# Four projection pieces ahead of each tile's scores, a rotation on VectorE, and exchange transfers from two engines

**Profile.** The page is one execution under the profiler, slowest core; times in us unless marked ns, Lnnn a source line. Parts: engine busy times, 40 slices in busy tenths (PEclk is TensorE's granted clock), DMA queues, the critical chain, the costliest instruction groups (busy, mean ns, idle before and its releaser), DMA issues.

```text
span 627.1 us, 12913 instructions
## 1 busy us (share of the span) xinstructions
PE 590.5 (94%) x4144; PEld 503.2 (80%) x4144; DVE 467.3 (75%) x815; ACT 372.1 (59%) x866; POOL 404.9 (65%) x404
## 2 busy tenths in 40 slices
PE   5999999999999989598999699899999999999997
PEld 5788888888888879598989588688888888888884
DVE  5599999999999887974557455475777777777773
ACT  4677777777777625385665676654444444444441
POOL 4577675767676744758567870086777777777940
PEclk9999999999999999698999899899999999999999
DMA  7111212121212005243323120017955556555401
GB/s 239 43 52 51 75 50 75 50 75 50 75 50 75 1 1 132 53 102 102 69 68 68 35 67 2 0 51 164 205 141 132 133 146 151 146 135 133 121 1 67
DMA packets 40526, 53.15 MB, mean 85 GB/s; under 512 B 7601, under 2 KB 29617, under 8 KB 40497
## 3 DMA queue, kind: packets, MB, share of 16 engines
q1 hardware_dynamic: 40496, 52.78, 32.5%
HBM read 43.06 MB, written 1.31 MB: 71 GB/s over the span
## 4 chain that ended last, share of the span: by engine, by line
PE 74%; POOL 12%; issue 7%; ACT 3%; DVE 2%; DMA 1%; SPq 0%; DVEq 0%; POOLq 0%
PE ps L1258 19%; PE ps L1260 18%; PE ps L1259 18%; POOL qkT L498 6%; PE ps L1323 5%; PE ps L1311 5%; POOL sw L494 5%; PE ps L1338 5%; PE ps L1468 1%; POOL resid L505 1%; PE ps L1479 1%; ACT probs L607 1%; POOL qkT L494 1%; DMA resid<-in_x 1%; PE ps L1530 0%
## 5 line engine op out<-in xcount | busy, mean ns | idle before, releaser
L509 POOL TENSOR_TENSOR w_hi<-w_raw,ones 128x256 fp32r<-128x256 f32 x80 | 76.0, 949 | 73.8 <-PE ps L1260 73.8
L1136 DVE TENSOR_TENSOR wqkv_lo<-tq,wqkv_hi 128x512 fp32r<-128x512 f32 x80 | 71.8, 935 | 62.1 <-ACT wqkv_hi L797 62.1
L797 ACT ACTIVATE wqkv_hi<-tq 128x512 fp32r<-128x512 f32 x80 | 46.6, 625 | 76.4 <-PE ps L1260 73.8
L511 POOL TENSOR_TENSOR w_lo<-w_raw,w_hi 128x256 fp32r<-128x256 f32 x80 | 84.3, 1054 | 6.3
L430 POOL TENSOR_TENSOR probs<-probs,rsum 128x512 f32<-128x512 f32 x32 | 49.4, 1545 | 53.2 <-DVE rsum L918 53.2
L1200 DVE TENSOR_TENSOR tq<-tq,cwb 128x512 f32<-128x512 f32 x64 | 71.9, 1161 | 0.8 <-ACT tq L788 0.6
L788 ACT ACTIVATE tq<-ps,hbias 128x512 f32<-128x512 f32 x72 | 49.6, 689 | 33.5 <-PE ps L1260 32.8
L902 DVE SCALAR_TENSOR_TENSOR cT_lo<-c_raw,nclT,cT_hi 128x256 fp32r<-128x256 f32 x64 | 65.6, 1063 | 1.2 <-ACT cT_hi L587 1.1
L1258 PE MATMUL ps<-xT_hi,w_hi 128*128 128x512 f32 x160 | 64.1, 401 | 1.9 <-ACT tq L788 1.0
L1260 PE MATMUL ps<-xT_hi,w_lo 128*128 128x512 f32 x160 | 64.0, 400 | 0.0
L1259 PE MATMUL ps<-xT_lo,w_hi 128*128 128x512 f32 x160 | 63.6, 398 | 0.0
(11 more groups left out here) (211 smaller groups left out, 1723.3 us busy)
## 6 DMA issues: line engine op xcount, KB each, us to landing
cwb<-cw_scratch SPq DMA_DIRECT2D x64, 256.0 KB, 3.9
c_raw<-in_keys_t SPq DMA_DIRECT2D x32, 256.0 KB, 2.6
w_raw<-in_L_ffn_w SPq DMA_DIRECT2D x64, 128.0 KB, 3.3
sw<-tq SPq DMA_DIRECT2D x56, 128.0 KB, 2.3
wraw<-in_L_attn_qkv_w SPq DMA_DIRECT2D x24, 128.0 KB, 2.4
w_raw<-in_L_ffn_sw SPq DMA_DIRECT2D x16, 128.0 KB, 2.5
resid<-in_x SPq DMA_DIRECT2D x2, 512.0 KB, 5.1
wraw<-in_L_attn_out_w SPq DMA_DIRECT2D x8, 128.0 KB, 2.6
```

Source lines behind the costliest of these rows:

```text
L509: nc.gpsimd.tensor_tensor(hi, raw, one, ALU.mult).then_inc(s["ffn_hi_ready"], 1)
L511: return nc.gpsimd.tensor_tensor(lo, raw, f32(hi), ALU.subtract)
L1136: nc.vector.tensor_tensor(h_lo[par][:, cols], hid[par][:, cols], f32(h_hi[par][:, cols]), ALU.subtract)\
```

**Old kernel.**

| | before |
|---|---|
| median of 3 runs | 626.87 us (626.68 to 629.14) |
| profiled execution | 628.84 us, span 627.1 us |
| PE busy | 590.5 us (94%) |
| DVE, ACT, POOL busy | 467.3, 372.1, 404.9 us |
| self-attention stage | about 232 to 370 us of the span |
| sw<-tq exchange, issue to landing | 2.3 us median |

**Computes.**

```python
x = x + cross_attention(layernorm(x), ctx)          # 16 heads of 16
x = x + self_attention(layernorm(x))                # 16 heads of 64, rotary
x = x + experts(layernorm(x))                       # top 8 of 64, and 2 shared

# the self-attention
qkv = x @ qkv_w + qkv_b
q, k = rope(q, k)      # r0 = t0*cos - t1*sin ; r1 = t1*cos + t0*sin, on pairs of channels
attn = softmax(q @ k.T / sqrt(64))
out = (attn @ v) @ out_w + out_b
```

**Change tried.** ScalarE and TensorE take all four pieces of a tile ahead of its scores. TensorE also projects the second tile's values ahead of the first scores, and the first scores wait for both tiles' value copies. VectorE rotates the last piece of each four, after the maximum of the scores, and takes the mixed values' low halves ahead of that maximum. Two of the four exchange transfers of two pieces are issued by ScalarE. Two transposes at the head of the expert stage go behind one hidden half.

```diff
-DVE_PIECES = (1, 3, 5, 7)
+DVE_PIECES = (1, 3, 5, 7, 11, 15, 19, 23, 27, 31)
 # SyncE, swap(n)
-                for i in range(BT):
+                for i in range(BT // 2):
 # GpSimd
-                for n in range(HP + 4 * t, HP + 4 * t + 4):
+                for n in range(HP + 4 * t, HP + 4 * t + 3):
                     rotate(n)
 # ScalarE, piece(n)
                 ins.then_inc(s["tq_ready"], 1)
+                if n % 2:
+                    slot = slot - 1
+                    act.wait_ge(s["tq_ready"], n + 1)
+                    if n >= HP:
+                        for done in rot_done[slot:slot + 2]:
+                            act.wait_ge(done, 1 if n < HP + SLOTS else n // SLOTS)
+                    for i in range(BT // 2, BT):
+                        to, of = i * S, (i ^ 1) * S
+                        target = qkT[1][to:to + S, n - 1:n + 1] if SLOTS <= n < HP else sw[to:to + S, slot:slot + 2]
+                        act.dma_start(target, tq[of:of + S, slot:slot + 2]).then_inc(sw_in[slot // 2], 16)
 # ScalarE, tile_step(t)
-                if t < TT - 2:
-                    piece(HP + 4 * t)
-                    piece(HP + 4 * t + 1)
+                for n in range(HP + 4 * t, HP + 4 * t + 4):
+                    piece(n)
                 if t == 0:
                     norm_std(4, TT)
+                    for i in range(VC):
+                        tile_values(1, 1, i)
                 if t == TT - 3:
                     norm_std(0, TT // 2)
                 own_scores(t)
-                if t < TT - 2:
-                    piece(HP + 4 * t + 2)
-                    piece(HP + 4 * t + 3)
-                exps(t)
                 if t > 0:
                     mixed_hi(t - 1)
+                exps(t)
                 if t in (1, 3):
                     tile_hi((t + 3) // 2)
-                for i in range(VC):
-                    tile_values(t + 1, (t + 1) % 2, i)
+                if t > 0:
+                    for i in range(VC):
+                        tile_values(t + 1, (t + 1) % 2, i)
                 diagonal(t)
 # VectorE, tile_step(t)
-                rope(HP + 4 * t)
-                rope(HP + 4 * t + 1)
+                for n in range(HP + 4 * t, HP + 4 * t + 4):
+                    rope(n)
...
-                below_max(t)
-                if t < TT - 2:
-                    rope(HP + 4 * t + 2)
-                    rope(HP + 4 * t + 3)
                 if t > 0:
                     mixed_lo(t - 1)
+                below_max(t)
+                rotate(HP + 4 * t + 3)
...
 # TensorE, project_values(t)
+                elif t == 1:
+                    pe.wait_ge(s["va_ready"], VC)
 # TensorE, head_scores(t)
-                pe.wait_ge(s["va_ready"], (t + 1) * VC)
+                if t > 0:
+                    pe.wait_ge(s["sc_ready"], t)
+                pe.wait_ge(s["va_ready"], max(t + 1, 2) * VC)
 # TensorE, tile_step(t)
-                if t < TT - 2:
-                    project(HP + 4 * t)
-                    project(HP + 4 * t + 1)
+                for n in range(HP + 4 * t, HP + 4 * t + 4):
+                    project(n)
+                if t == 0:
+                    project_values(1)
                 head_scores(t)
-                if t < TT - 2:
-                    project(HP + 4 * t + 2)
-                    project(HP + 4 * t + 3)
                 if t > 0:
                     head_mix(t - 1)
-                if t in (1, 3):
-                    tile_t((t + 3) // 2)
-                project_values(t + 1)
-                if t > 0:
+                    if t in (1, 3):
+                        tile_t((t + 3) // 2)
+                    project_values(t + 1)
                     head_out(t - 1)
 # TensorE, head of the expert stage
-            stream_t(4)
-            stream_t(5)
             pe.wait_ge(s["silu_done"], 2)
             pe.wait_ge(s["w1_ready"], 4)
             hidden_half(1, 3, 0)
+            stream_t(4)
+            stream_t(5)
```

More of the change, by code:

```diff
@@ L1053, in add_out, with tile_step @@
                 nc.vector.tensor_tensor(row, ps[:, bank, 0:D], row, ALU.add).then_inc(s["x2_ready"], 1)
-            def tile_step(t, meanwhile=None):
-                rope(HP + 4 * t)
-                rope(HP + 4 * t + 1)
+            def tile_step(t):
+                for n in range(HP + 4 * t, HP + 4 * t + 4):
+                    rope(n)
                 if t == 0:
@@ L1061, in tile_step @@
                     norm_stats(0, TT // 2, s["x2_ready"], lambda t: t + 1)
-                    nc.vector.scalar_tensor_tensor(nmr[:], mv[:, 0:TT // 2, 0], -1.0, rstd[:, 0:TT // 2], ALU.mult, ALU.mult)                      .then_inc(s["nmr_ready"], 1)
+                    nc.vector.scalar_tensor_tensor(nmr[:], mv[:, 0:TT // 2, 0], -1.0, rstd[:, 0:TT // 2], ALU.mult, ALU.mult)\
+                      .then_inc(s["nmr_ready"], 1)
                 if t + 4 < TT:
                     tile_norm(t + 4)
-                below_max(t)
-                if t < TT - 2:
-                    rope(HP + 4 * t + 2)
-                    rope(HP + 4 * t + 3)
                 if t > 0:
                     mixed_lo(t - 1)
-                probabilities(t, (lambda: tile_lo((t + 3) // 2)) if t in (1, 3) else meanwhile)
-                if t > 0 and not meanwhile:
+                below_max(t)
+                rotate(HP + 4 * t + 3)
+                probabilities(t, (lambda: tile_lo((t + 3) // 2)) if t in (1, 3) else None)
+                if t > 0:
                     add_out(t - 1)
```

**Effect.** New time over old: 1.0373, so slower.

The changed kernel takes 651.44 us (median of 4 runs, 649.29 to 652.29) against 627.47 us for the kernel before: a ratio of 1.0373, with a 95% interval of 1.0339 to 1.0408. It is 24 us slower.

A forecast was written before the change was run, and what follows sets the result against it. ScalarE's program-order loop was taken to become the limit. About 8 us for four periods plus 6 us at the start, less about 6 us at the end, sum to +8 us: 634 us, range 621 to 643 us.

The forecast's parts named there:

- The rotation waits go nearly completely: Self-attention, TensorE: waits for rotated queries and keys, 6.7 us before the first scores and 7.8 us before three later, nearly vanish.
- ScalarE's loop is 19.1 us against 17.0 us, and costs about 8 us in four periods: ScalarE per tile: 12.4 us copies to diagonal, 3.1 evictions, 2.6 issues, 1 rotation; 19.1 against 17.0 us, four periods about 8.
- The pieces and issues: ScalarE between diagonal and next score copies: four piece evictions 3.1 us, four transfer issues at SyncE's 0.64 us 2.6 us.
- VectorE's rotation was put at 1 us: VectorE's rotation, between maximum and probabilities, adds an estimated 1 us to ScalarE's loop.
- The 12.4 us from the start of the score copies to the end of the diagonal: ScalarE stretch read from the earlier profile, 343.82 to 356.23 us, taken as the base of the 19.1 us loop.
- The start loses 6 us: First scores wait for the second tile's value copies, behind the last four tiles' norm on ScalarE: an estimated 6 us lost.
- The end gives back 6 us: End of the stage: the last long rotation wait, 4.3 us, and a lowered clock behind it give back about 6 us.
- the sum of +8 us: Whole kernel: about 8 us for four periods, 6 us lost at the start, about 6 us given back at the end.
- The way named to the other side: If an issue hardly occupies ScalarE, loop about 16.5 us, most of 14.5 us rotation waits gained, 615 us; chance faster 0.2.

**Why the direction was right and the size was not.**

The forecast was 634 us, slower, by ScalarE's program becoming the limit. The change measured 651.4 us against 627.5 us, so the direction held, and the size was a third of what came.

**The main cause.** The new order puts everything that ScalarE does for a tile into one serial loop: score copies, mixed values, exponentials, diagonal, four pieces. Between them ScalarE waits for VectorE; the waits for TensorE's scores that were its slack before (12.1 us from 260 to 380 us) are gone but for the first tile (4.1 us). Two additions stand inside that loop: four transfer issues on ScalarE, and VectorE's rotation, which the diagonal waits for. The chain that ended last now runs through VectorE, ScalarE and its issues (12%, 9% and 2% of the span), and no longer through GpSimd (12% before, 0% after). With both additions taken out and the order kept, the kernel took 634.4 us, so they carry 17.1 of the 24 us. The distance of one tile's score copies from the next is 17.6 us without them and 20.7 us with both; before the change it was 17.2 us. Each was also put back alone: the issues gave 643.2 us (+8.8) and the rotation 644.7 us (+10.4), in sum 2 us more than both together. The rest is the late start: with the norm of the last four tiles moved out of the way of the first tile as well, the kernel with the new order took 626.9 us, 7.5 us less than with the order alone, and as long as the kernel before. The kernel before also has that norm ahead of its first score copies, and moving it there was not tried.

**"The rotation waits go nearly completely": it held, and saved no time by itself.** TensorE's 6.7 and 7.8 us of waits for rotated pieces are gone from the trace of the changed kernel. But even in the kernel without the additions and the late start the time is 626.9 us: in its trace, from 228 to 372 us, new waits for ScalarE's score copies (6.0 us) and for VectorE (5.7 us for cosine parts, 4.4 us for low halves) stand in their place.

**"ScalarE's loop is 19.1 us against 17.0 us, and costs about 8 us in four periods": this step failed, by half.** The loop is 20.7 us in three of the four periods and 23.4 us in the last, and the four cost 16.2 us (85.5 against 69.3 us). The pieces and issues were sized well: 5.7 us forecast, 5.93 us from 299.82 to 305.75 in the changed kernel. Three terms were not:

- VectorE's rotation was put at 1 us, an estimate that names no row. In the second to the fifth tile, beside GpSimd, its two operations take 2.9 to 3.5 us (1.78 and 1.11 in the second). The diagonal's wait for the transposed probabilities grew from at most 2.5 us with the order alone to 3.6 to 4.2 us, and the stretch from the score copies to the end of the diagonal by a mean of 1.9 us (second to fifth tile) when the rotation was added to the order alone, and of 1.5 us when it was added to the order with the issues. It also holds up the low halves of the next two tiles' input, for which TensorE's next pieces wait. The trace before already had the price: there VectorE rotates four of the first eight pieces beside GpSimd, and the first of them took 3.24 us:

```profile
245.38 1.58 DVE L1014 TENSOR_TENSOR sw<-sw,rope_sin 128x512 f32<-128x512 f32 x1
247.00 1.66 DVE L1017 TENSOR_TENSOR qkT<-qkT,sw 128x512 f32<-128x512 f32 x1
```

- The 12.4 us from the start of the score copies to the end of the diagonal already hold two of the four piece copies (1.57 us at 346.22), so the sum counts them twice. Against this, the step that puts the mixed values' copies ahead of the maximum of the scores (1.09 us on ScalarE and 1.29 us on VectorE) was put at nothing. With the order alone this stretch holds no piece and took 12.0 to 14.2 us from the second tile to the fifth. That 12.4 us came near it is luck.
- The last of the four periods holds the norm of the first four tiles, ahead of the score copies. It is 23.4 us long (347.22 to 370.66), 17.8 us before the change. The forecast took all four as equal. With the order alone this period is 20.5 us, so part of it belongs to the order.

**"The start loses 6 us": the mechanism was right, the term too small.** The first scores waited for the second tile's value copies, which stood behind the norm, and started at 265.04 us instead of 258.25; the first score copies started 6.2 us late (268.86 against 262.70). The second tile's started 10.7 us late, since issues and rotation lengthen the first turn too. Of that, 6.4 us remain with the order alone, and moving the norm gave 7.5 us back.

**"The end gives back 6 us": nearly.** From the sixth tile's score copies to the first expert activation it took 34.3 us instead of 38.7, 4.5 us less. The seventh tile's scores waited 1.0 us instead of 4.35 and took 2.06 us instead of 3.79; in the six microseconds with that long wait (356 to 362 us) the granted clock before was 0.50 of full speed. Of the 16 us that the sum of +8 us lacks, the four periods make 8, the start 5 and the end 1.5.

**The way named to the other side, that an issue hardly occupies ScalarE, did not come.** Two issues between a diagonal and the next score copies took 1.2 to 1.5 us on ScalarE. It is not their length alone that makes them cost time: the same issues in the order before left the kernel at 627.0 us. There they ran where ScalarE would have waited for TensorE's scores (waits that fell from 12.1 to 4.3 us) and partly while VectorE subtracted the maximum; in the changed kernel only the first tile's scores are still waited for.

Not tried, and so open: VectorE's rotation alone in the order before. So it is shown for the issues that they cost time only in the new order, and not shown for the rotation.

**What to carry to other kernels.**

An engine with a low busy share (ScalarE was at 59%) can still limit a stage when its program is one chain of hand-offs: measure the distance between two turns of the same instruction, and add to it what a change puts between them. Work that fills a wait can cost nothing where it stands, as the issues did in the old order, and most of its length once a reordering takes the wait away (1.9 us of the 2.6 to 3.3 us of issues in a turn); so cost a reordering and the work it carries together. A price for an operation is best read where the same operation already runs beside the same neighbour. A norm or another hand-off between two engines that a reordering puts ahead of a copy is paid by whoever waits for that copy.

**What the runs showed of the hardware.**

VectorE's rotation depends on whether GpSimd works beside it. In the first tile, with GpSimd idle, its two operations took 0.69 us each; in the second, with GpSimd at work, 1.78 and 1.11 us (timelines of DVE and of POOL of the changed kernel):

```profile
272.61 0.69 DVE L1023 TENSOR_TENSOR sw<-sw,rope_sin 128x512 f32<-128x512 f32 x1
273.33 0.69 DVE L1026 TENSOR_TENSOR qkT<-qkT,sw 128x512 f32<-128x512 f32 x1
...
291.45 1.78 DVE L1023 TENSOR_TENSOR sw<-sw,rope_sin 128x512 f32<-128x512 f32 x1
293.27 1.11 DVE L1026 TENSOR_TENSOR qkT<-qkT,sw 128x512 f32<-128x512 f32 x1
```

```profile
291.06 1.62 POOL L498 TENSOR_TENSOR qkT<-qkT,sw 128x512 f32<-128x512 f32 x1
292.65 1.18 POOL L505 TENSOR_TENSOR resid<-resid,bout 128x256 f32<-128x256 f32 x1
```

Each of the two slowed operations ended 0.55 us after the GpSimd operation that ran when it started (293.23 after 292.68, 294.38 after 293.83). The same holds for all eight rotation operations of the second to the fifth tile (0.54 to 0.55 us), so VectorE seems to have waited for the other's end. So work moved from GpSimd to VectorE is slowed by what stays on GpSimd. The Trainium skill's page "SBUF — State Buffer", section "SBUF: two separate sides", says that a VectorE operation with two inputs in SBUF and a GpSimd operation that reads SBUF exclude each other for a whole instruction; the trace agrees, in the growth from 0.69 to 1.78 us and in these ends.

Issuing the exchange from two engines made it hardly faster. Median from issue to landing (of the kernel before, then of the changed one):

```profile
sw<-tq SPq DMA_DIRECT2D x56, 128.0 KB, 2.3
```

```profile
sw<-tq ACTq DMA_DIRECT2D x28, 128.0 KB, 3.0
sw<-tq SPq DMA_DIRECT2D x28, 128.0 KB, 2.9
```

The order is not what lengthens the landing: with the order alone, all transfers from SyncE, the median is 2.3 us, and with ScalarE's issues alone in the order before it is 3.0 and 2.9 us. From the end of the first two pieces' copies to the first rotation on GpSimd it took 4.5 us before (237.87 to 242.38) and 4.2 us after (238.17 to 242.33). The Trainium skill's page "DMA: Bandwidth & Descriptors", section "Issuing engines are not separate DMA queues", says that all issuing engines share the same 16 DMA engines, so that a second issuer saves issue time only, and that this time is usually small relative to the transfer. The trace fits the first: the second issuer made this exchange 0.3 us faster and each landing longer. It differs on the second: two issues held ScalarE for 1.42 us beside a landing of 3.0 us, and in the new order ScalarE's issues cost 8.8 us in all.
